# Second layer of a four-layer graph network: explicit weight tiles in place of 0/1 steps

### Which function is being tuned?

```python
h = jnp.maximum(_layernorm(x, axis=-1), 0.0)
x = x + _L1_gnn_ref(h, adj, adj[None], W, a_src, a_dst, beta_tilde, W_out)

def _L1_gnn_ref(x, adj, prior, W, a_src, a_dst, beta_tilde, W_out):
    x_proj = jnp.einsum('bnd,hdf->bhnf', x, W)
    e_src = jnp.einsum('bhnf,hf->bhn', x_proj, a_src)
    e_dst = jnp.einsum('bhnf,hf->bhn', x_proj, a_dst)
    e = jax.nn.leaky_relu(e_src[..., :, None] + e_dst[..., None, :], 0.2)
    e = e + (softplus(beta_tilde) * jnp.log(prior + 1e-6))[:, None, :, :]
    e = jnp.where(adj > 0, e, finfo.min)
    attn = jax.nn.softmax(e, axis=-1)
    h = jnp.einsum('bhij,bhjf->bhif', attn, x_proj)
    return h.transpose(0, 2, 1, 3).reshape(B, N, D) @ W_out.T
```

### What does the change do?

The second layer's weights are formed directly: a tile is the mask times the larger of a row factor (one row per head, spread over the partitions) and a column factor (one number per partition), in f32. The common factor is multiplied into the values beforehand (`vf1`). VectorE makes 21 of the 32 pairs of tiles per batch element, one instruction a tile, with the row read from PSUM. For the other 11 pairs ScalarE does two passes per tile (ReLU of the row minus the column factor, then the column factor added back) and GpSimd multiplies the mask in. `MAKER1` gives the order of the pairs ("V" VectorE, "G" ScalarE and GpSimd) in which TensorE consumes them; each maker has a ring of three pairs. TensorE multiplies 32 columns of values (16 of them, and 16 times the factor for the denominator) with the tile in f32, so the result comes out transposed and is turned back per head (`turn1`). The rows of heads 1 to 7 for ScalarE are spread by DMA, those for VectorE by TensorE (`spread1`). Signs, steps, the three bf16 parts, the sums over them and GpSimd's mixing are gone. The core of the diff:

```diff
-POOL_SPLIT = 5
 SHIFT, GTOP, QTOP = 40.0, 75.0, 110.0
-ACT_TILES = 6
+FAR = QTOP + SHIFT
+MAKER1 = "VVGV" "VGVV" "GVVG" "VGVV" "GVGV" "VGVG" "VVGV" "VGVV"
+VEC_AT = [n for n in range(len(MAKER1)) if MAKER1[n] == "V"]
+GPS_AT = [n for n in range(len(MAKER1)) if MAKER1[n] == "G"]
+RING1 = 3
+OUT1_AT = {3: 0, 4: 1, 5: 2, 7: 3, 8: 4, 10: 5}
...
-        kview = arena[:, 1, :].bitcast(BF16)
-        r1 = kview[:, 0:NT * H1 * 6 * F1].rearrange("p (t h s r f) -> p t h s r f", h=H1, s=2, r=3, f=F1)
+        vf1 = arena[:, 1, 0:NT * H1 * 32].rearrange("p (t h f) -> p t h f", h=H1, f=32)
+        gam = arena[:, 0, :].rearrange("p (s n) -> p s n", n=N)
+        ctx1 = arena[:, 1, NT * H1 * 32:NT * H1 * 32 + N].rearrange("p (s n) -> p s n", n=HALF)
+        made1 = maps[:, 0:2 * RING1, :]
+        spare1 = parts[:, :, :, :].rearrange("p a b n -> p (a b n)").bitcast(F32).rearrange("p (s n) -> p s n", n=N)
+        cut1 = (maps[:, 6, :], maps[:, 7, :], spare1[:, 0, :], spare1[:, 1, :], spare1[:, 2, :], flat(hn[:, :, :]))
+        gamp = gsum[:, :, :, :].rearrange("p t h f -> p (t h f)")[:, 0:N]
...
+                sp.wait_ge(gam8_ready.sem, gam8_ready.at(b, 1))
+                for h in range(1, H1):
+                    if h >= 5:
+                        sp.wait_ge(over1.sem, over1.at(b, 2 * made_by("G", 4 * (h - 3))))
+                    gam_in[h % 4].by(sp.dma_start(
+                        gam[:, h % 4, :], gamp[h:P:H1, :].unsqueeze(1).broadcast_to([P // H1, H1, N])), 16)
...
-                gp.wait_ge(g_out.sem, g_out.at(b, NT))
-                for h in range(H1):
-                    gp.wait_ge(t_out.sem, t_out.at(b, h + 1))
-                    ts = gat_views(H1, F1)[2]
-                    ta, tb = ts[:, :, h, 0, :], ts[:, :, h, 1, :]
-                    wA, wB = (ew[:, k, :, h:h + 1].broadcast_to([P, NT, F1]) for k in range(2))
-                    link(gp.tensor_tensor(tb, gsum[:, :, h, :], tb, ALU.subtract))
-                    link(gp.tensor_tensor(ta, ta, wA, ALU.mult))
-                    link(gp.tensor_tensor(tb, tb, wB, ALU.mult))
-                    link(gp.tensor_tensor(ta, ta, lone[:, :, h * F1:(h + 1) * F1], ALU.add))
-                    mixed.by(gp.tensor_tensor(ta, ta, tb, ALU.add))
+                gp.wait_ge(lin_out.sem, lin_out.at(b, 1))
+                gp.wait_ge(weights.sem, weights.at(b, 2))
+                vf1_ready.by(gp.tensor_tensor(vf1[:, :, :, 0:DH1], w1.rearrange("p t (h f) -> p t h f", h=H1),
+                                              vf1[:, :, :, DH1:32], ALU.mult))
+                for k, n in enumerate(GPS_AT):
+                    for odd in range(2):
+                        tile = cut1[2 * (k % RING1) + odd]
+                        gp.wait_ge(lifted1.sem, lifted1.at(b, 2 * k + odd + 1))
+                        cut1_ready.by(gp.tensor_tensor(tile, tile, mask_t[:, 2 * (n % 4) + odd, :], ALU.mult))
...
-                act.wait_ge(lin_out.sem, lin_out.at(b, 1))
-                rows(0, 0, sbc[:, 0, :])
-                signs(0, range(4), sbc[:, 0, :], H1, 0)
+                act.wait_ge(bias1_ready.sem, bias1_ready.at(b, 1))
+                act.wait_ge(rows_ps.sem, rows_ps.at(b, 2))
+                capped1.by(act.activation(gamp[:, :].rearrange("p (a n) -> p a n", a=2), ps[:, 4:6, :], ACT.Relu,
+                                          bias=bias1[:, 0:1], scale=SLOPE - 1.0))
+                act.wait_ge(capped1.sem, capped1.at(b, 1))
+                gam8_ready.by(act.activation(gamp[:, :], gamp[:, :], ACT.Exp, bias=bias3[:, 1:2], scale=-1.0))
                 act.wait_ge(args_ready.sem, args_ready.at(b, 1))
-                weights.by(act.activation(ew[:, :, :, :], arg[:, :, :, :], ACT.Exp))
-                signs(0, range(4, ACT_TILES), sbc[:, 0, :], H1, 0)
-                for h in range(1, H1):
-                    rows(h, 2 * (h % 2), sbc[:, h % 2, :])
-                    signs(h, range(ACT_TILES), sbc[:, h % 2, :], H1, h)
+                weights.by(act.activation(ew[:, 1, :, :], arg[:, 1, :, :], ACT.Exp, bias=cols[:, 1:2],
+                                          scale=SLOPE - 1.0))
+                weights.by(act.activation(vf1[:, :, :, DH1:32],
+                                          arg[:, 0, :, :].unsqueeze(3).broadcast_to([P, NT, H1, 32 - DH1]), ACT.Exp,
+                                          bias=cols[:, 0:1]))
+                act.wait_ge(weights.sem, weights.at(b, 1))
+                minus_q.by(act.mul(ew[:, 0, :, :], ew[:, 1, :, :], -1.0))
+                act.wait_ge(minus_q.sem, minus_q.at(b, 1))
+
+                def out1(h):
+                    act.wait_ge(pv1.sem, pv1.at(b, 5 * NT // 2 * (h + 1)))
+                    if h >= 2:
+                        act.wait_ge(turned1.sem, turned1.at(b, h - 1))
+                    ctx1_out.by(act.copy(ctx1[:, h % 2, :], ps[:, 4 + h % 2, :]))
+
+                for k, n in enumerate(GPS_AT):
+                    if k in OUT1_AT:
+                        out1(OUT1_AT[k])
+                    h, jt = n // 4, 2 * (n % 4)
+                    if h == 0:
+                        act.wait_ge(gam0_ps.sem, gam0_ps.at(b, 1))
+                        src = ps[:, 4:6, :]
+                    else:
+                        act.wait_ge(gam_in[h % 4].sem, gam_in[h % 4].at(b, 32 if h >= 5 else 16))
+                        src = gam[:, h % 4, :].rearrange("p (a n) -> p a n", a=2)
+                    if k >= RING1:
+                        act.wait_ge(pv1.sem, pv1.at(b, 5 * GPS_AT[k - RING1] + 5))
+                    for odd in range(2):
+                        over1.by(act.activation(cut1[2 * (k % RING1) + odd].rearrange("p (a n) -> p a n", a=2), src,
+                                                ACT.Relu, bias=ew[:, 0, jt + odd, h:h + 1]))
+                    for odd in range(2):
+                        tile = cut1[2 * (k % RING1) + odd]
+                        act.wait_ge(over1.sem, over1.at(b, 2 * k + odd + 1))
+                        lifted1.by(act.activation(tile, tile, ACT.Identity, bias=ew[:, 1, jt + odd, h:h + 1]))
+                out1(H1 - 2)
+                out1(H1 - 1)
                 turn_out(flat(bufd[:, :, :]), 4, 2)
...
+                def factors1():
+
+                    def banks1():
+
+                        for g, bank in enumerate((2, 3, 7)):
+                            k = min(3, NT - 3 * g)
+                            yield slice(3 * g, 3 * g + k), ps[:, bank, 0:k * (D + 2 * H1)].rearrange(
+                                "p (t c) -> p t c", c=D + 2 * H1)
+
+                    ve.wait_ge(rows_ps.sem, rows_ps.at(b, 1))
+                    link(ve.tensor_reduce(dmc[:, :], ps[:, 6:8, :], AX.XY, ALU.max))
+                    bias1_ready.by(ve.tensor_scalar(bias1[:, 0:1], dmc[:, 0:1], SLOPE - 1.0, GTOP, ALU.mult,
+                                                    ALU.add))
+                    top_diag.by(ve.tensor_scalar(dmdiag[0:H1, :], ident[0:H1, 0:H1], dmc[0:H1, 0:1], None,
                                                  ALU.mult))
...
+                    ve.wait_ge(lin_ps.sem, lin_ps.at(b, IN1_PS + 1))
+                    for tiles, acc in banks1():
+                        ins = ve.tensor_copy(sd[:, tiles, 0:2 * H1], acc[:, :, D:D + 2 * H1])
+                    link(ins)
+                    ve.wait_ge(top_ps.sem, top_ps.at(b, 1))
+                    link(ve.tensor_tensor(arg[:, 0, :, :], sd[:, :, H1:2 * H1],
+                                          ps[:, 6, 0:H1].unsqueeze(1).broadcast_to([P, NT, H1]), ALU.subtract))
+                    args_ready.by(ve.tensor_scalar(arg[:, 1, :, :], arg[:, 0, :, :], -FAR, None, ALU.max))
+                    for tiles, acc in banks1():
+                        ins = ve.tensor_copy(w1[:, tiles, :], acc[:, :, 0:D])
+                    lin_out.by(ins)
...
-                split_high(H1, F1, r1, v1[:, :, :, :], 0)
-                split_rest(H1, F1, r1, v1[:, :, :, :])
...
-                    steps(h, h, sbc[:, h % 2, :])
-                    if h == 0:
-                        g_sums()
-                    else:
-                        t_sums(h - 1)
...
+                def scaled1(p):
+
+                    ve.wait_ge(turned1.sem, turned1.at(b, 2 * p + 2))
+                    acc = ps[:, 6 + p % 2, :].rearrange("p (k a e f) -> p a k e f", k=HT, a=2, e=2)
+                    rd = rden[:, 4 * HT * (p % 2):4 * HT * (p % 2 + 1)].rearrange("p (a k e) -> p a k e", a=2, e=2)
+                    lone = empty[:, :].rearrange("p (a k) -> p a k", a=2).unsqueeze(3).broadcast_to([P, 2, HT, 2])
+                    link(ve.tensor_tensor(rd, acc[:, :, :, :, DH1], lone, ALU.add))
+                    link(ve.reciprocal(rd, rd))
+                    out = bufc[:, :, :].rearrange("p (a k) (h f) -> p a k h f", a=2, f=DH1)
+                    for a in range(2):
+                        ins = ve.tensor_tensor(out[:, a, :, 2 * p:2 * p + 2, :], acc[:, a, :, :, 0:DH1],
```

(170 more changed lines are left out.)

230 lines of the change are left out of this document (53 added, 177 removed).

### Where does the old version spend its time?

The page is one execution under the profiler, slowest core; times in us unless marked ns, Lnnn a source line. Parts: engine busy times, 40 slices in busy tenths (PEclk is TensorE's granted clock), DMA queues, the critical chain, the costliest instruction groups (busy, mean ns, idle before and its releaser), DMA issues.

```text
span 3474.1 us, 51779 instructions
## 1 busy us (share of the span) xinstructions
PE 2504.4 (72%) x16245; PEld 1180.8 (34%) x16245; DVE 2480.2 (71%) x6878; ACT 1688.0 (49%) x1869; POOL 1455.1 (42%) x954
## 2 busy tenths in 40 slices
PE   2677966678756887569785696856967569666795
PEld 1243342422424224242242422333233332424324
DVE  4787657976578766777667785777857778577774
ACT  1463625645346454365443654535645446345462
POOL 1333723446243452435533364333634237243372
PEclk9877978879888898788897888977989779887797
DMA  2001000010000100001000010000100000000100
GB/s 74 7 1 33 6 7 7 1 37 1 7 7 1 37 1 8 7 1 37 1 8 7 4 35 1 8 7 14 24 1 8 7 21 18 1 7 1 27 11 7
DMA packets 47309, 43.12 MB, mean 12 GB/s; under 512 B 14576, under 2 KB 33648, under 8 KB 47024
## 3 DMA queue, kind: packets, MB, share of 16 engines
q1 hardware_dynamic: 43952, 36.42, 4.3%
q10 hardware_dynamic: 3072, 3.15, 0.4%
HBM read 10.03 MB, written 4.19 MB: 4 GB/s over the span
## 4 chain that ended last, share of the span: by engine, by line
issue 37%; POOL 26%; PE 19%; DVE 11%; ACT 5%; POOLq 1%; DVEq 0%; ACTq 0%
POOL maps L491 14%; PE ps L1516 4%; DVE maps L969 2%; PE ps L1240 2%; PE ps L1268 2%; PE ps L1230 2%; PE ps L1221 2%; POOL bufd L453 2%; PE ps L1332 2%; POOL rstd L423 2%; DVE maps L933 1%; POOL arena L478 1%; POOL arena L475 1%; POOL arena L479 1%; ACT parts L580 1%
## 5 line engine op out<-in xcount | busy, mean ns | idle before, releaser
L491 POOL TENSOR_TENSOR maps<-maps,mask_t 128x1024 f32<-128x1024 f32 x304 | 645.9, 2135 | 295.1 <-ACT maps L633 295.1
L633 ACT ACTIVATE maps<-ps,bias 128x1024 f32<-128x1024 f32 x512 | 561.9, 1114 | 310.1 <-PE ps L1412 192.3
L580 ACT ACTIVATE parts<-maps,sd 128x1024 bf16<-128x1024 f32 x384 | 412.1, 1138 | 211.0 <-DVE maps L933 205.0
L1060 DVE CUSTOM_DVE_ANT_0 junk<-ps,block_n,mhalf 128x512 bf16<-128x512 f32 x512 | 359.6, 747 | 71.8 <-issue 69.6
L1412 PE MATMUL ps<-arena 97*128 97x512 bf16 x1024 | 359.5, 395 | 41.6 <-ACT maps L633 41.6
L1060 DVE CUSTOM_DVE_ANT_0 junk<-ps,block_n 128x512 bf16<-128x512 f32 x512 | 334.8, 686 | 65.9 <-issue 61.7
L1379 PE MATMUL ps<-arena 96*128 96x512 bf16 x896 | 363.2, 411 | 13.3 <-DVE mhalf L1060 4.4
L969 DVE SCALAR_TENSOR_TENSOR maps<-ps,nlim_t 128x1024 f32<-128x1024 f32 x256 | 301.5, 1220 | 85.5 <-PE ps L1268 84.3
L593 ACT ACTIVATE maps<-maps 128x1024 f32<-128x1024 f32 x256 | 269.9, 1057 | 149.2 <-DVE maps L969 144.3
L1347 PE MATMUL ps<-arena,maps 128*128 128x102 bf16 x4096 | 254.1, 216 | 111.8 <-DVE maps L936 61.8
L933 DVE TENSOR_TENSOR maps<-parts,nlim_t 128x1024 bf16<-128x1024 bf16 x384 | 305.6, 854 | 15.3 <-ACT parts L580 8.8
(11 more groups left out here) (246 smaller groups left out, 4357.6 us busy)
## 6 DMA issues: line engine op xcount, KB each, us to landing
arena<-parts SPq DMA_DIRECT2D x672, 32.0 KB, 2.0
maps<-in_adj SPq DMA_DIRECT2D x1, 4096.0 KB, 12.7
xin<-in_x SPq DMA_DIRECT2D x8, 512.0 KB, 4.0
out_x<-xr SPq DMA_DIRECT2D x8, 512.0 KB, 3.2
arena<-parts ACTq DMA_DIRECT2D x96, 32.0 KB, 2.0
wqkv<-in_L_gnn_w_qkv SPq DMA_DIRECT2D x1, 192.0 KB, 4.8
ffn<-in_L_gnn_w SPq DMA_DIRECT2D x2, 64.0 KB, 3.5
bufd<-in_L_gnn_a SPq DMA_DIRECT2D x1, 128.0 KB, 3.7
```

Source lines behind the costliest of these rows:

```text
L491: gated.by(gp.tensor_tensor(tile, tile, mask_t[:, n % NT, :], ALU.mult))
L580: sign_ready.by(act.activation(sign[:, k % 4, :], src, ACT.Sign, bias=sd[:, jt, nh + h:nh + h + 1]))
L633: p2_ready.by(act.activation(maps[:, n % 8, :].rearrange("p (a n) -> p a n", a=2), ps[:, 2 * (n % 2):2 * (n % 2) + 2, :], ACT.Sigmoid, bia ...
L1060: nat_used.by(ve.tensor_tensor_reduce(junk[:, k % 3, :], ps[:, 6 + k % 2, :], block_n[:, it, half * HALF:(half + 1) * HALF], -1.0, half_mi ...
```

### What were the times without the change?

| | |
|---|---|
| time, median of 3 runs | 3475.64 us (3470.94 to 3476.96) |
| profiled execution | 3476.08 us, its span 3474.1 us |
| mean granted TensorE clock, share of full speed | 0.843 |
| TensorE matmul (PE) busy | 2504.4 us, 72% of the span |
| VectorE (DVE) busy | 2480.2 us, 71% |
| ScalarE (ACT) busy | 1688.0 us, 49% |
| GpSimd (POOL) busy | 1455.1 us, 42% |
| second layer's signs on ScalarE (L580) | x384, 412.1 us busy |
| second layer's steps on VectorE from signs (L933) | x384, 305.6 us busy |
| second layer's sums over the steps on TensorE (L1347) | x4096, 254.1 us busy |

### What was expected?

VectorE set the old second layer's pace, about 107 us per element; afterwards four streams close to 55 us run side by side. 12 + 62 + 4 = 78 us, 29 us less, times eight saves 232 us: 3243 us, range 3170 to 3330 us.

### Faster or slower?

Faster: a run takes 6.7% less time than it did.

The kernel after takes 3241.44 us (median of 4 runs, 3235.31 to 3249.70) against 3473.31 us before (median of 4 runs, one more than when the table of the time before was made); the ratio is 0.9333 with a 95% interval of 0.9308 to 0.9358. That is 231.9 us, or 29.0 us for each of the eight batch elements. The profiled execution took 3249.70 us, its span 3247.8 us; the mean granted TensorE clock is 0.855 (0.843 before).

A forecast was written before the change was run, and what follows sets the result against it.

The forecast's parts named there:

- The size: Second layer of each of eight batch elements: stage 29 us shorter, all on the path, giving 3243 us in total.
- 12 us ahead of the loop: Second layer before its tile loop: row products, the maximum, two exponentials and copies take about 12 us per element.
- 62 us of loop: Second layer's tile loop: four engines side by side, each close to 55 us, allowed 62 us with fill and stalls.
- 4 us behind it: Second layer after the tile loop: the last copy, turn and scaling take 4 us per element.
- VectorE's 42 tiles: VectorE in the loop: 42 tiles at 1.22 us make 51 us per element, plus some 5 us of small scalings.
- TensorE's spreads of rows and turns of heads: TensorE in the second layer: spreading the rows and turning the heads back, estimated at another 20 us per element.
- ScalarE's 44 passes: ScalarE in the loop: 22 tiles in two passes at 1.06 us, 47 us per element, plus about 5 us of copies.
- TensorE's value products: TensorE in the loop: 64 f32 tiles by 32 columns, costed at the third layer's 34.9 us of busy time.
- what the layer held beside eight heads at 8.3 us: Old second layer: heads are two thirds of the 107 us stage; the rest is splitting into bf16 parts and mixing.
- The step that missed: After the second layer's last scaling: no change in time was counted there; the stage's 29 us saving passed on whole.
- The allowance of 7 us in the loop for fill and stalls: Second layer's loop: 62 us allowed for streams close to 55 us, run in one order with rings of three pairs.
- The rival, TensorE at half clock for the whole loop: Second layer: half-clock TensorE holds both rings back, stage 126 us, 19 us longer, total 3628 us; chance of slower 0.05.

### Why was the prediction right, and where a step missed?

The main cause of the measured 231.9 us: in each of the eight passes the second layer lost serial work that made no tiles. Cutting the values into three bf16 parts stood alone ahead of the first tile; with it, and one multiplication ahead of it, left out of the kernel before, the time fell by 82.4 us. The sums of the values over the whole mask held up the first head; with them left out, it fell by 55.6 us. If the two add, which was not run, they are 138 us, or 60% of the gain. The rest is read from one element's timeline and stood in no run of its own. The way from the copied input to the first tile fell from 27.4 to 10.3 us; less the 10.3 us of the splitting, that leaves 6.7 us, 54 us over eight elements. From the last product to the last scaling, where the mixing stood, it fell from 7.2 to 3.8 us, 27 us over eight. The loop for itself is only some 4 us shorter: 72.5 us before, of which 7.0 were the mask sums, against 61.2 us, 35 us over eight. Against that some 30 us were lost behind the last scaling, where 11.5 us became 15.2.

- The size. The prediction gave 3243 us; 3241.44 us came. The layer was to be 29 us shorter per element; from copy to copy it is 28.0 us shorter in the element read, by the medians 29.0 us; the two profiled executions, 3476.08 and 3249.70 us, are 28.3 us per element apart.
- The terms of the layer. 12 us ahead of the loop were 10.3, 62 us of loop were 61.2, 4 us behind it were 3.8. VectorE's 42 tiles take 50.7 us busy per element (405.6 / 8; neighbouring tiles overlap, so it is less than 42 times 1271 ns), foreseen 51; GpSimd's mask takes 2.15 us, foreseen 2.13; TensorE's spreads of rows and turns of heads 21.2 us, where 20 had been estimated and no row of the kernel before shows them. ScalarE's 44 passes take 48.7 us, foreseen 47, and TensorE's value products, the sums over the tiles, 39.0 us, foreseen 34.9, as part of them ran at a lower clock.
- What the prediction did not name. It put what the layer held beside eight heads at 8.3 us down to the splitting and the mixing. The sums over the whole mask are missing there: the first head took 15.9 us, and without them the kernel took 55.6 us less. The forecast did not suffer, as it took the layer before as a whole, 107 us.
- The step that missed is the end: the prediction let what follows the last scaling run as it did before. After the last turn of a head TensorE's order holds eight products that add the mean for nodes without neighbours. They run 1034.50 to 1038.28 us, at a granted clock of 0.50, while the scaling is done at 1035.59 us, so the transposes that need it start 2.6 us behind its end; in the kernel before they started 0.5 us ahead of that end. With these products left out the kernel took 3220.05 us, 21.4 us less. That the sum was met is so in part by chance: the 3.8 us that the stretch behind the scaling became longer stood against 2.7 us that the stretches ahead of, in and behind the loop came out shorter than foreseen (75.3 us against 78).
- The allowance of 7 us in the loop for fill and stalls, 62 us for four streams of up to some 55, was right in size, and the prediction gave no cause for it. The runs show most of one. ScalarE's two passes with its copies, and GpSimd's mask behind them, finish some pairs late. TensorE takes the pairs in one order, waits, and behind the longest waits runs the next products, turns and row spreads at a lower clock; so VectorE gets its next row late. With ScalarE's and GpSimd's work halved VectorE's tiles waited for no row (36.2 us over the kernel otherwise), the loop was 54.8 us where it was 61.2, and the kernel took 3197.72 us. With GpSimd's half of that alone it took 3216.75 us; GpSimd then stood 180.6 us in all for ScalarE where it stood 39.2. No run tells what the lower clock adds to the late pair itself.
- The rival, TensorE at half clock for the whole loop, was right as a mechanism and wrong in extent: the clock granted over the loop was 0.92. Halving the columns of the value products moved the time by only 10.7 us, though it is no clean test, as the clock over the loop fell to 0.81 with them. The windows of one element of the kernel after show it (us, busy time of PE, PEld, DVE, ACT and POOL, granted clock, share of the DMA engines, GB/s):

```profile
1006.00:1012.00 6.00, 5.91 (x48) 1.90 (x40) 3.78 (x7) 5.25 (x7) 4.75 (x3) 1.00 0.00 0
1012.00:1015.10 3.10, 0.00 (x0) 0.00 (x0) 3.10 (x4) 3.10 (x4) 3.10 (x3) 1.00 0.00 0
1015.10:1022.40 7.30, 7.29 (x32) 2.72 (x36) 3.14 (x3) 5.58 (x6) 6.09 (x3) 0.53 0.01 2
1022.40:1031.80 9.40, 7.55 (x65) 2.48 (x65) 8.06 (x10) 0.59 (x1) 2.28 (x2) 1.00 0.00 0
```

TensorE is busy at full clock, does nothing for 3.1 us, and then works for 7.3 us at a granted clock of 0.53, nearly all of it at the lower of the two levels, 1.2 GHz. In the timeline of that stretch the same turn of a head takes 1.10 and then 1.97 us, the same spread of a row 1.13 and then 2.08 us, and VectorE stands behind it:

```profile
1006.90 1.10 PE L1352 MATMUL ps<-fold,arena 128*128 128x64 f32 x8
...
1008.93 1.13 PE L1314 MATMUL ps<-gsum,ident 64*128 64x512 f32 x4
...
1015.11 0.63 PE L1339 MATMUL ps<-parts,arena 128*32 128x512 f32 x2 [3.20 <-POOL hn L480]
...
1016.55 1.97 PE L1352 MATMUL ps<-fold,arena 128*128 128x64 f32 x8
...
1020.32 2.08 PE L1314 MATMUL ps<-gsum,ident 64*128 64x512 f32 x4
...
1022.53 4.86 DVE L1022 SCALAR_TENSOR_TENSOR maps<-ps,ew,mask_t 128x1024 f32<-128x1024 f32 x4 [4.30 <-PE ps L1314]
```

The Trainium skill, "TensorE: Matmul & The Clock Gate", section "HAM oscillation — how this bites in real kernels", describes this for a kernel that waits for DMA: a wait between two bursts of products drops the clock, and the next burst starts slow. The trace agrees, here with a wait for a tile: the turn took 1.10 us before it and 1.97 us behind it.

### What carries over to other kernels?

Add up a stage from its first input to the next stage's first input, not its loop alone: here 82.4 and 55.6 of 232 us were preparation and side sums, by two edits of the old kernel that could have been run first (whether they add was not run). Where several makers feed one consumer in a fixed order, a late stream can cost more than its lateness, since the consumer's idle time can halve its clock, and what it owes to the other makers then comes late as well: here a wait of 3.2 us, and behind it one of 4.3 us on VectorE. And work that nobody waits for yet, placed in an in-order queue ahead of work that somebody does, is paid as far as it outlasts what the latter waits for: 3.78 us of small products cost 2.6 us here, as they stood in front of the transposes. Moving them behind was not run; leaving them out gave 21.4 us.

### What did the runs show of the hardware?

- A short idle time of TensorE was dear: after 3.1 us of it, 7.3 us of nearly unbroken work ran at a granted clock of 0.53. With ScalarE's and GpSimd's passes halved, so that VectorE's tiles waited for no row, the clock was 1.00 over the whole 54.8 us of the loop.
- In the kernel before, GpSimd's mixing step (128x136) took 0.76 us at 1079.41 us, beside VectorE's steps, and 0.43 us at 1120.20 us, when VectorE had no step left: it ended a sum out of PSUM until 1120.5 us and then stood idle, and the mixing steps behind it took 0.43 us as well. VectorE's steps read two tiles from SBUF. After, VectorE reads the row from PSUM and only the mask from SBUF, and GpSimd's mask is not slowed: 2146 ns in the mean, 2127 ns for one at 1020.45 us while VectorE stood idle. The Trainium skill, "GPSIMD Engine Reference", section "1. Specifications", says that GpSimd shares its SBUF interfaces with VectorE, and that VectorE's instructions in a 2-port perf mode or with two SBUF inputs contend with it; both traces agree. It was not tried with the row in SBUF.
